# Totals and projection between the score pairs, and a ring of PSUM banks in the FFN

**Trace summary.** How to read it: one execution, slowest core, us unless ns; L and a number is a source line. 1 busy time by engine, 2 the same in 40 slices (tenths; PEclk the granted TensorE clock), 3 DMA queues, 4 the chain that set the end, 5 groups by cost and what they waited for, 6 DMA issues and landing times.

```text
span 2286.8 us, 31369 instructions; the slowest of 8 cores (2266.7 to 2286.8 us)
## 1 busy us (share of the span) xinstructions
PE 1773.6 (78%) x10247; PEld 626.3 (27%) x10416; DVE 1601.6 (70%) x1745; ACT 1378.9 (60%) x1472; POOL 59.7 (3%) x79
## 2 busy tenths in 40 slices
PE   0577868888888888888888874786677787777777
PEld 0233312222222222222222221232233333332333
DVE  3566558676676767666767766848588888888892
ACT  4444469999999999999999994965421111111200
POOL 1000000000000000000000010000000000000000
PEclk9799989999999999999999997998799998988989
DMA  9743264232322223113122272111223233233224
GB/s 274 135 115 75 52 179 158 71 84 61 87 57 59 84 61 91 53 60 84 61 80 66 61 183 91 38 42 37 68 98 111 92 129 110 102 119 111 92 92 138
DMA packets 124267, 215.10 MB, mean 94 GB/s; under 512 B 68304, under 2 KB 68432, under 8 KB 120528
## 3 DMA queue, kind: packets, MB, share of 16 engines
q1 hardware_dynamic: 93696, 149.12, 21.2%
q0 software_dynamic: 30128, 59.77, 10.7%
q10 hardware_dynamic: 288, 4.19, 0.6%
HBM read 186.98 MB, written 34.47 MB: 97 GB/s over the span
## 4 chain that ended last, share of the span: by engine, by line
PE 33%; ACT 18%; DVE 18%; issue 12%; DVEq 11%; DMA 7%; SPq 1%; ACTq 1%; POOL 0%; POOLq 0%
ACT pb L585 15%; PE pv_ps L1177 7%; PE s_ps L1159 7%; PE aux L1107 4%; PE sm_ps L1185 4%; DVEq L1016 3%; DVEq L980 3%; DVE qt L1018 2%; PE gu_ps L1266 2%; DVE hq L1034 2%; PE dn_ps L1288 2%; DMA xs<-x 2%; DVEq L724 2%; DVEq L1001 2%; DMA wv<-wqkv 1%
## 5 line engine op out<-in xcount | busy, mean ns | idle before, releaser
L585 ACT ACTIVATE pb<-s_ps,negc 128x1024 bf16<-128x1024 f32 x1024 | 1063.0, 1113 | 129.1 <-PE s_ps L1161 126.7
L1159 PE MATMUL s_ps<-qb,kb 64*128 64x512 bf16 x1024 | 379.5, 383 | 150.7 <-ACT pb L585 133.7
L1161 PE MATMUL s_ps<-qb,kb 64*128 64x512 bf16 x1024 | 387.1, 391 | 0.0
L1177 PE MATMUL pv_ps<-pb,vb 128*64 128x512 bf16 x2048 | 321.9, 394 | 28.5 <-DVE so L850 27.8
L624 ACT ACTIVATE qa<-qt 128x2048 bf16<-128x2048 f32 (+1 forms) x32 | 57.7, 1803 | 309.0 <-DVE qt L1003 309.0
L1266 PE MATMUL pj_ps<-h2q,wgu 128*128 128x512 bf16 x689 | 178.8, 415 | 75.3 <-DVE hq L1034 73.8
L1107 PE MATMUL aux<-h,wqk 128*128 128x512 bf16 x660 | 202.6, 392 | 20.8 <-DVE nall L749 10.5
L1266 PE MATMUL gu_ps<-h2q,wgu 128*128 128x512 bf16 x690 | 174.4, 407 | 45.0 <-DVE hq L1034 43.9
L1288 PE MATMUL dn_ps<-hq,wd 128*128 128x512 bf16 x691 | 172.2, 410 | 44.3 <-DMA wd<-wq_dr 43.3
L1185 PE MATMUL sm_ps<-pb,ones 128*32 128x512 bf16 x2048 | 205.9, 392 | 0.0
L1159 PEld LDWEIGHTS s_ps<-qb,kb 64*128 64x128 bf16 x1024 | 92.2, 93 | 404.1 <-issue 397.8
(11 more groups left out here) (131 smaller groups left out, 2100.1 us busy)
## 6 DMA issues: line engine op xcount, KB each, us to landing
wgu<-wq_dr SPq DMA_DIRECT2D x44, 1024.0 KB, 4.9
wd<-wq_dr SPq DMA_DIRECT2D x41, 512.0 KB, 4.8
xs<-x SPq DMA_DIRECT2D x8, 2048.0 KB, 13.9
wtile<-wmod POOLq DMA_DIRECT2D x16, 1024.0 KB, 5.1
wq_dr<-wout SPq DMA_DIRECT2D x32, 512.0 KB, 3.7
wtile<-wgate POOLq DMA_DIRECT2D x11, 1024.0 KB, 8.1
wtile<-wup POOLq DMA_DIRECT2D x11, 1024.0 KB, 8.3
wtile<-wdown POOLq DMA_DIRECT2D x10, 1024.0 KB, 8.6
```

What stands on the lines that cost most here:

```text
L585: e.activation(pbuf[G % NPB][:], s_ps[G % 2][:], AF.Exp, bias=negc[pp % 2][:], scale=0.125).then_inc(s_E, 1)
L1159: e.matmul(s_ps[G % 2][:, 0:512], kb[u][0:64, P * kt:P * (kt + 1)], qb[u][0:64, QS * qs:QS * (qs + 1)], start=True, stop=True, tile_positi ...
L1161: e.matmul(s_ps[G % 2][:, 512:1024], kb[u][64:128, P * kt:P * (kt + 1)], qb[u][64:128, QS * qs:QS * (qs + 1)], start=True, stop=True, tile ...
L1177: e.matmul(pv_ps[64 * hi:64 * hi + 64, :], vb[pp % 2][:, kt + u, 64 * hi:64 * hi + 64], pbuf[(G + u) % NPB][:, QS * hi:QS * (hi + 1)], sta ...
```

**Old kernel.**

| what | us |
|---|---|
| median of 3 runs | 2278.46 |
| profiled execution's own time | 2288.37 |
| its span, slowest core | 2286.8 |
| TensorE busy, whole span | 1773.6 (78%) |
| VectorE busy, whole span | 1601.6 (70%) |
| ScalarE busy, whole span | 1378.9 (60%) |
| ScalarE busy, 600 to 900 us (attention) | 275.67 of 300 |
| TensorE busy, 600 to 900 us | 260.69 of 300 |
| VectorE busy, 1600 to 2287 us (FFN) | 149.24 + 170.12 + 170.62 + 44.62 of 687 |
| TensorE busy, 1600 to 2287 us | 145.80 + 157.24 + 149.37 + 66.49 of 687 |
| granted TensorE clock, 600 to 900 us | 1.00 |
| granted TensorE clock, 1600 to 2287 us | 0.88 to 0.91 |

**Task.**

```python
h = layernorm(x) * (1 + ca) + sa
x = x + ga * attention(h)            # softmax(q k^T / 8) v, then a projection
h = layernorm(x) * (1 + cb) + sb
gate, y = fp4_linear(h, w_gate), fp4_linear(h, w_up)
x = x + gb * fp4_linear(silu(gate) * y, w_down)

def fp4_linear(x, w):                # 16 neighbours share one scale
    scale = max(abs(x), over 16) / 6 # the same for w
    return einsum(round_to_fp4(x / scale) * scale, round_to_fp4(w / scale) * scale)
```

**Modification.** In attention the totals leave `weigh` and lag one pair more behind; they and the first projection matmul of a step are issued between the two scores. The weighing of a block's first pair is no longer put off to the third step. Projection matmuls are spread anew over the steps. An exponential now waits for the totals of the tile that held its buffer, and the eviction of the weighed values no longer waits for the totals.

```diff
 def weigh(G): ...
-    if kt == 0 and b >= 1:
+    i.then_inc(s_PV, 2)
+def total(G):
+    b, kt = divmod(G, KT)
+    if kt == 0 and b >= 1:
         e.wait_ge(s_sev, b)
...
-    i.then_inc(s_PV, 2)
+    i.then_inc(s_SM, 2)
...
+            def part(j, n0, n1):
+                for u in range(3):
+                    lo, n = sum(MM[u][:j]), MM[u][j]
+                    if tiles and n > n0:
+                        project(t + u, lo + n0, lo + min(n, n1))
             for j in range(KT // 2):
                 G = KT * b + 2 * j
                 score(G)
+                if G >= 4:
+                    total(G - 4)
+                part(j, 0, 1)
                 score(G + 1)
-                if j == 2:
-                    weigh(G - 4)
-                if j != 1 and G >= 2:
+                if G >= 2:
                     weigh(G - 2)
+                part(j, 1, KC)
...
-    MID_MM = ((0, 4, 0, 2, 2, 0, 0, 0, 0, 0, 0, 0, 0, 0, 0, 0),
-              (0, 0, 0, 0, 0, 2, 1, 2, 1, 2, 0, 0, 0, 0, 0, 0),
-              (0, 0, 0, 0, 0, 0, 0, 0, 0, 0, 2, 1, 1, 2, 1, 1))
+    MID_MM = ((2, 1, 2, 1, 2, 0, 0, 0, 0, 0, 0, 0, 0, 0, 0, 0),
+              (0, 0, 0, 0, 0, 1, 2, 1, 2, 2, 0, 0, 0, 0, 0, 0),
+              (0, 0, 0, 0, 0, 0, 0, 0, 0, 0, 1, 1, 2, 1, 1, 2))
...
-    LAST_MM = ((0, 8, 0, 0, 0, 0, 0, 0, 0, 0, 0, 0, 0, 0, 0, 0),
+    LAST_MM = ((2, 2, 2, 2, 0, 0, 0, 0, 0, 0, 0, 0, 0, 0, 0, 0),
...
-                    e.wait_ge(s_PV, G - NPB + 1)
+                    e.wait_ge(s_SM, G - NPB + 1)
```

```diff
+    ring = gu_x + pj_ps + dn_ps
...
-    g_ps, u_ps = [gu_x[0], pj_ps[0]], [gu_x[1], pj_ps[1]]
...
+    DN_ORDER = ((3, 0, 1, 2), (0, 1, 2, 3), (2, 3, 0, 1), (2, 0, 1, 3))
...
-        size = {"n": 2, "f": 5, "b": 3}
+        size = {"n": 2, "f": 4, "b": 3}
...
+        def absolute(i):
+            kind, k, n, w, c0, m = PIECES[i]
+            if kind == "x":
+                e.wait_ge(s_h2, k + 1)
+            else:
+                e.wait_ge(s_mu, FIC * k + c0 + n)
+            if i >= 3:
+                e.wait_ge(s_h2q if PIECES[i - 3][0] == "x" else s_hq, NTH[i - 3] + 1)
+            e.activation(qa[i % 3][:, 0:n * w].rearrange("p (c n) -> p c n", c=n), place(i), AF.Abs).then_inc(s_ab, 1)
...
-                    e.activation(silu_sb[n % 2][:], g_ps[n % 2][:], AF.Silu).then_inc(s_si, 1)
-                    after(("g", n))
+                    e.activation(silu_sb[n % 2][:], ring[GU_AT[n][0]][:], AF.Silu).then_inc(s_si, 1)
+                    if n > FIC * q:
+                        after(("g", n - 1))
+                after(("g", FIC * (q + 1) - 1))
...
-            e.tensor_scalar(qa_i[b][:, 0:n * w // 2].rearrange("p (c n) -> p c n", c=n), src_i,
-                            0x7fff7fff, None, ALU.bitwise_and)
-            e.drain()
-            yield
+            e.wait_ge(s_ab, i + 1)
...
-                    e.wait_ge(s_res, m + 1)
-                    e.dma_start(out_r[:, oc, QS * q:QS * (q + 1)],
-                                x_own[:, oc, QS * q:QS * (q + 1)]).then_inc(d_out, 16)
...
 def prog_gpsimd(e):
...
+        for m in range(4 * KC):
+            q, oc = divmod(m, KC)
+            e.wait_ge(s_res, m + 1)
+            e.dma_start(out_r[:, oc, QS * q:QS * (q + 1)],
+                        x_own[:, oc, QS * q:QS * (q + 1)]).then_inc(d_out, 16)
```

More of the change, by code:

```diff
@@ L121, in build @@
     with contextlib.ExitStack() as m1:
+        ones1x = sb("ones1x", [1, P], F32, m1)
+        ident = sb("ident_sb", [P, P], F32, m1)
         wv_sb = sb("wv", [P, KC, D], BF16, m1)
@@ L137, in build @@
     with contextlib.ExitStack() as m3:
+        sb("ones1x_again", [1, P], F32, m3)
+        sb("ident_again", [P, P], F32, m3)
         O = sb("O", [P, KC, T], BF16, m3)
@@ L152, in build @@
         with contextlib.ExitStack() as m6a:
+            sb("consts_again", [P, 2 * P], F32, m6a)
             sb("O_again", [P, KC, T], BF16, m6a)
             xb = [sb(f"xb{i}", [P, QS], BF16, m6a) for i in range(2)]
-            xsq = [sb(f"xsq{i}", [P, QS], BF16, m6a) for i in range(2)]
             rstd = [sb(f"rstd{i}", [P, QS], F32, m6a) for i in range(2)]
@@ L160, in build @@
         qt = [sb(f"qt{i}", [P, QN], F32, m6) for i in range(2)]
-        qa = [sb(f"qa{i}", [P, QN], BF16, m6) for i in range(2)]
+        qa = [sb(f"qa{i}", [P, QN], BF16, m6) for i in range(3)]
         qs_ = [sb(f"qs{i}", [P, 512], F32, m6) for i in range(2)]
-        rc = sb("rc", [P, 512], F32, m6)
-        silu_sb = sq
+        xsq = silu_sb = sq
         with contextlib.ExitStack() as m6s:
@@ L218, in build @@
     d_v = sems("d_v", 2)
-    s_S, s_E, s_PV, s_oev, s_sev = (sem(n) for n in ("s_S", "s_E", "s_PV", "s_oev", "s_sev"))
+    s_S, s_E, s_PV, s_SM, s_oev, s_sev = (sem(n) for n in ("s_S", "s_E", "s_PV", "s_SM", "s_oev", "s_sev"))
     d_s1, d_s2, d_s3, d_s4 = sems("d_s1_", 2), sems("d_s2_", 2), sems("d_s3_", 2), sems("d_s4_", 2)
@@ L227, in build @@
     d_wg, d_wd = sems("d_wg", 2), sems("d_wd", 4)
-    s_qt, s_qa = sem("s_qt"), sem("s_qa")
+    s_qt, s_qa, s_ab, s_spr = sem("s_qt"), sem("s_qa"), sem("s_ab"), sem("s_spr")
     s_gu, s_si, s_mu, s_hq = (sem(n) for n in ("s_gu", "s_si", "s_mu", "s_hq"))
-    s_dc, s_dn, s_res, d_out = (sem(n) for n in ("s_dc", "s_dn", "s_res", "d_out"))
+    s_dc = sems("s_dc", 4)
+    s_dn, s_res, d_out = (sem(n) for n in ("s_dn", "s_res", "d_out"))
     def barrier(e, k):
@@ L252, in plan @@
     def plan():
-        pieces, order, count, ends = [], [], {}, {}
+        pieces, order, count, ends, beside, ready = [], [], {}, {}, {}, []
         queue, run, pending = [], [], []
-        size = {"n": 2, "f": 5, "b": 3}
+        size = {"n": 2, "f": 4, "b": 3}
         def push_x(k):
@@ L262, in push_x @@
             queue.append(("f", len(pieces) - 1))
+            ready.append(len(pieces) - 1)
         def push_h(q, g):
@@ L267, in push_h, with begin @@
                 queue.append(("f", len(pieces) - 1))
+                ready.append(len(pieces) - 1)
+        def begin(slot):
+            while ready and (ready[0] < 3 or ("b", ready[0] - 3) in ends):
+                i = ready[0]
+                if pieces[i][0] == "x" and not all(("n", k) in ends for k in ((pieces[i][1],) if pieces[i][1] < 2 else range(4, 8))):
+                    break
+                beside.setdefault(slot, []).append(("abs", ready.pop(0)))
         def step(slot):
+            begin(slot)
             if not run:
@@ L285, in step @@
                 ends[item] = slot
+                if item[0] != "b":
+                    beside.setdefault(slot, []).append(({"n": "mod", "f": "mag"}[item[0]], item[1]))
+                begin(slot)
             return True
@@ L335, in plan, with place, banks @@
                                      or (nk == "down" and pc[0] == "h" and pc[1] == nq)])
[L336 to L345, removed]
+        assert not queue and not pending and not run and not ready
+        return pieces, order, count, beside
+    PIECES, ORDER, COUNT, BESIDE = plan()
+    NTH = [sum(p[0] == PIECES[i][0] for p in PIECES[:i]) for i in range(len(PIECES))]
+    def place(i):
+        kind, k, n, w, c0, m = PIECES[i]
+        return h2q[:, :, w * k:w * (k + 1)] if kind == "x" else hq[k % 2][:, c0:c0 + n, w * m:w * (m + 1)]
+    def banks():
+        at, tenant, gu, dn = 0, [None] * 8, [], []
+        for kind, q in STAGES:
+            for i in range((FIC if kind == "up" else KC) * q, (FIC if kind == "up" else KC) * (q + 1)):
+                width = 2 if kind == "up" else 1
+                old = [tenant[(at + k) % 8] for k in range(width)]
+                (gu if kind == "up" else dn).append(
+                    (at % 8, max([n + 1 for k, n in filter(None, old) if k == "up"], default=0),
+                     max([n + 1 for k, n in filter(None, old) if k == "down"], default=0)))
+                for k in range(width):
+                    tenant[(at + k) % 8] = (kind, i)
+                at += width
+        return gu, dn
+    GU_AT, DN_AT = banks()
     def prog_sync(e):
@@ L441, in prog_sync @@
                     nxt = m + 1
[L443 to L446, removed]
+                    for g in DN_ORDER[m % 4]:
+                        per = HG[g][1] // 2
+                        if g < 3 and nxt < 4 * KC and nxt % (KC // per) == 0:
+                            if g == DN_ORDER[m % 4][-1]:
+                                e.wait_ge(s_dn, m + 1)
+                            else:
+                                e.wait_ge(s_dc[g], sum(DN_ORDER[i % 4][-1] != g for i in range(m + 1)))
                             e.dma_start(wd[g][:], wq_dr[WD0[g] + (nxt // (KC // per)) % per]).then_inc(d_wd[g], 16)
-                    e.wait_ge(s_res, m + 1)
-                    e.dma_start(out_r[:, oc, QS * q:QS * (q + 1)],
-                                x_own[:, oc, QS * q:QS * (q + 1)]).then_inc(d_out, 16)
         e.wait_ge(d_out, 16 * 4 * KC)
@@ L623, in magnitude @@
             e.wait_ge(s_qt, i + 1)
```

(77 more changed lines are left out.)

9 lines of the change are left out of this document (3 added, 6 removed).

**After the run.** Run time went down by 6.1%.

The changed kernel takes 2141.68 us, the median of 4 runs, against 2278.41 us: a ratio of 0.9387, with a 95% interval of 0.9369 to 0.9406. The profiled execution after has a span of 2137.8 us, on core 7.

The account below looks back on a forecast made before the run. Attention was taken as bound by ScalarE's exponentials, the FFN by waits between engines, with VectorE becoming its floor. The sum was 2278 - 65 - 55 = 2158 us, between 2100 and 2215, with chance 0.94 for faster.

Parts of the forecast that it names:

- 65 us in attention: Attention: totals and one projection matmul between the two scores take about 65 of ScalarE's 111.6 us idle behind the second score.
- 55 us in the FFN: FFN: silu first, eight banks, absolute values off VectorE and stores on another queue together take off about 55 us.
- The mechanism: Attention: TensorE has time but in the wrong place, waiting 129.8 us for a score buffer while the next first score comes late.
- The fear that the first weighing of a block: Attention, part of the slower case (chance 0.03): each block's weighing, one pair earlier, stalls behind VectorE's eviction; no separate size.
- silu first: FFN: with silu first and eight banks, most of the engines' waits can overlap; not priced alone.
- the forecast chain: FFN: VectorE's multiply waits 58.3 us for silu, which stands behind ScalarE's long magnitudes.
- TensorE's long waits for the multiply: FFN: TensorE waits 63.8 and 39.4 us for the multiply that frees its two pairs of banks; most can overlap.
- the ring: FFN: the eight banks, which with silu first let most waits overlap; not priced alone.
- The absolute values: FFN: they leave VectorE, 15.4 us on the hidden pieces, for about 1.8 us a piece on ScalarE.
- the floor: FFN: VectorE, busy 535 of 687 us from 1600 us on, becomes the limit once the other waits overlap.
- The feared price: FFN, slower case (chance 0.03): VectorE waits some 2 us for ScalarE's absolute values on each of 32 pieces; kernel at 2295 us.
- the last down stage: FFN: stores on another queue let weight loads go out earlier, counting most here; TensorE waits 43.3 us for down weights.

**Why the prediction was right, and where its sizes were off.**

The kernel was forecast at 2158 us, between 2100 and 2215, from 65 us in attention and 55 us in the FFN; it takes 2141.68 us.

The main cause of the outcome is in attention: with the totals and the projection put back behind the second score, and nothing else undone, the kernel took 2221.66 us, so their place between the two scores is worth 80 of the 137 us. The mechanism was the forecast one: TensorE had time, but in a wait ahead of the second score, while the next first score came late. With both behind, a step from one second score to the next took 2.33 us in the trace, where two exponentials take 2.07 us. TensorE's wait for a score buffer fell from 133.7 to 29.2 us over attention, and ScalarE's idle time ahead of its exponentials from 129.1 to 59.8 us.

The step that was mis-sized is this term: 65 us were taken off, 80 came. The forecast counted only idle time, and that fell by 69.3 us. But exponentials that follow without a gap also overlap, four of 1.11 us each in 4.13 us, and with more of them back to back the busy time fell by 12.7 us too. The Trainium skill states such an overlap ("ScalarE: Activation LUTs", section "What ACT_TABLE_LOAD costs"): about 93 ns for back-to-back activations; here it is (4 x 1.113 - 4.13) / 3 = 0.107 us.

The forecast named totals and projection together. With the totals alone between the scores the kernel took 2156.26 us, with the projection alone about 2180 us: the totals carry most, probably because they are in every step and the projection is not. The fear that the first weighing of a block, now one step earlier, would wait for the eviction did not come true: TensorE waited 27.0 us for it over attention, twice and once for 24.1 us, where one wait of 27.8 us stood before.

The FFN's 55 us were met: with attention put back, the FFN's change alone brought the kernel from 2278.4 to about 2223.5 us. That the number fits so well is in part luck, because the reasons given for it, which the forecast did not price one by one, were unequally right.

Right was silu first, and it is the main cause here: with silu put behind the side work again, the kernel took 2210.92 us, 69 us more, and the FFN was as long as in the old kernel (688.2 against 686.0 us). VectorE's multiply waited 75.3 us for silu in the old kernel, 19.4 us in the new one, and 98.6 us with silu put back. The trace of the old kernel has the forecast chain itself (timeline, 1663 to 1672 us):

```profile
1666.22 1.91 ACT L624 ACTIVATE qa<-qt 128x2048 bf16<-128x2048 f32 x1 [7.51 <-DVE qt L1003]
1668.03 0.58 ACT L647 ACTIVATE sq<-pj_ps 128x512 bf16<-128x512 f32 x1
...
1668.71 0.69 DVE L1034 TENSOR_TENSOR hq<-sq,pj_ps 128x512 bf16<-128x512 bf16 x1 [2.59 <-ACT sq L647]
```

ScalarE waits 7.51 us for VectorE, then does a magnitude, and silu follows it without a gap while VectorE waits. Followed back one by one, 51 of the 75.3 us were waits for a silu that ran right behind a magnitude, 19 us for one behind the side work of the normalisation, and only 5 us for one that had itself waited for TensorE; in the new kernel 2.6 us are left behind a magnitude. The Trainium skill says that ScalarE's queue is strictly first in, first out ("PSUM — Partial Sum Buffer", section "Engine vs sequencer instructions"); the trace with silu put back agrees, where two silu started only at 1575.21 us, behind 8.28 us in which ScalarE waited for VectorE and a magnitude of 1.91 us.

Wrong was the step that started from TensorE's long waits for the multiply, which with eight banks should overlap. They fell from 117.7 to 66.8 us, but an up product now waits for banks that down products still hold, 32.7 us, and a down stage waits 15.6 us for its rounded features. In sum TensorE waits 117.7 us for VectorE, as before; on the other cores the sums are 112 to 121 us before and 109 to 119 us after. With two fixed pairs of banks in place of the ring the kernel took 2150.58 us, 9 us more, and that sum was 125.8 us, 8.1 us more. So the ring gave 9 us, and the rest of the waiting moved.

The absolute values were expected to relieve VectorE, the floor. Put back on VectorE they cost 8 to 12 us for 19.5 us of work, as 12.2 us of waiting for ScalarE went at the same time. VectorE is thus near the limit but not the floor: it is busy 514 of 620 us after the change. The feared price, some 2 us for each of 32 pieces, came to these 12.2 us in three places.

With the down weights loaded and summed in the old fixed order and the stores back on the queue that loads them, the kernel took 2161.7 to 2163.4 us, about 21 us more, and TensorE's wait for weights was 75.8 instead of 11.3 us. The forecast put this gain mostly into the last down stage; but from the old kernel to the new the three runs of down stages shrank by 9.2, 14.1 and 10.2 us.

Undone one at a time, the FFN's pieces come to 69 + 21 + 9 + 8 to 12 us, about twice the 55 us of all together. They lean on each other, probably because with the absolute values on ScalarE a silu behind the side work waits for two long steps of a piece where the old kernel had one. What silu first would bring to the old FFN alone was not run, nor order and queue apart.

**What to carry to other kernels.**

Where one engine limits a stage and yet idles, measure the step of the engine that feeds it from one hand-over to the next and compare it with the limit (2.33 against 2.07 us here); then move into its wait any work that nobody waits for, and leave the rest. On an engine that works in order, put the short step that others wait for ahead of long steps that themselves wait. And before one row of a list of waits is priced, add up all rows of that engine and see which of them come in its place: with two fixed pairs of banks TensorE waited 51.5 us longer for the multiply, but only 8.1 us longer in all, and that cost 9 us.

**What the runs showed of the hardware that was not expected.**

The granted TensorE clock in the FFN differs between kernels that run the same up and down matmuls: its mean was 0.89 of full speed before, 0.94 after, 0.92 with the old down order and stores, and 0.90 with silu behind. TensorE's busy time for them was 521.9 us before and 485.2 us after (in the trace of before some 40 of the 2112 records are missing). Within the kernel after, sixteen matmuls took 3.61 us at 1646.83 us, behind a wait of 0.79 us, and 6.35 us at 1654.60 us, behind a wait of 4.16 us; from 1656 to 1660 us the granted clock was 0.50 of full speed, from 1647 to 1650 us it was 1.00, and single matmuls lie between 376 and 634 ns. So a part of what a shorter wait gives back may come as faster matmuls. The Trainium skill puts it this way ("TensorE: Matmul & The Clock Gate", section "What's actually happening"): the clock has two levels, 1.2 and 2.4 GHz, the lower is the default, and activity releases it. That agrees with these two groups. How much of the 55 us is the clock was not measured apart. Little of it shows in VectorE's waits that end with TensorE: those for down products fell by 4.8 us, from 40.5 to 35.7 us, and those for a silu that had waited for TensorE were 5 of the 75.3 us before.
